# Transposes of the node stage by a detour through DRAM and VectorE, with the low halves made by GpSimd

### What does this kernel compute?

```python
h = jnp.maximum(_layernorm(x, axis=-1), 0.0)
x_src = (h @ W_src.T)          # per edge and per loop edge
a = softmax over the edges of a target of leaky_relu(x_src . att_src + x_dst . att_dst)
out = segment_sum(x_src[src] * a * edge_weight, dst) + bias
z = _layernorm(out + h, ln1_g, ln1_b)
ff = jax.nn.gelu(z @ ffn_W1.T + ffn_b1) @ ffn_W2.T + ffn_b2
return x + _layernorm(z + ff, ln2_g, ln2_b)
```

### What was edited?

From group 2 on h, and from group 1 on z, are no longer transposed by TensorE. SyncE stores the tile to a DRAM buffer (`h_rows`, `z_rows`) as rows of nodes, waits for the store, and loads it back in four transfers, each into 32 partitions, in pieces of 64 numbers, so that one VectorE transpose of 32x32 blocks over 128x1024 (`turn`, L1249) finishes the job into `h_t` or `z_t` in SBUF. ScalarE then casts all 1,024 columns in one instruction and GpSimd subtracts for the low half (L713, L717). The first groups keep TensorE's way with columns reordered. For the layout the 256 rows of w1, of the lift weights, of b1 and g1 are permuted, so their loads are cut into four each. Other moves: h is made one iteration earlier (`input_relu` for `i + 3` at m = 6), `lift_add` at the end of the iteration before, the statistics of y at the start, `z_hi` at m = 6; the accumulators of ffn2 alternate between `ps_a` and `ps_t`, which is free now; GpSimd's list is in another order. One message buffer less is loaded ahead (SB 18 for 19).

```diff
@@ SyncE
+            def quarters(n, tile, rows_n, stored_n, landed, turned, to):
+                wait_count(sp, landed, 64 * (n - 1))
+                sp.dma_start(rows_n[n % 2].rearrange("(t p) d -> p t d", p=P), tile).then_inc(stored_n, 16)
+                sp.wait_ge(stored_n, 16 * (n + 1))
+                wait_count(sp, turned, n)
+                for q in range(QS):
+                    sp.dma_start(to[SQ * q:SQ * q + SQ, :, :], rows_n[n % 2].rearrange("(j n) (q e) -> q n j e", n=SQ, q=QS)[q]).then_inc(landed, 16)
...
-                g, o = i + 4, i - 1
-                if g.exists(NG):
+                g, o, n, b = i + 4, i - 1, i + 1, i + 3
+                if g.exists(NG) and g.n >= NB:
                     load_nodes(g)
+                if n.exists(NG) and n.n >= 1:
+                    sp.wait_ge(z_ready, n.n + 1)
+                    quarters(n.n - 1, z, z_rows, z_stored, z_quarters, z_turned, zq)
+                if b.exists(NG):
+                    sp.wait_ge(nh_ready, TG * b.n + TG)
+                    quarters(b.n - 2, h[:, b.par, :, :], h_rows, h_stored, h_quarters, h_turned, hq)
@@ SyncE, the loads at the start (w_lift and g1 likewise)
-            sp.dma_start(w1, w1_t.rearrange("(k p) n -> p k n", p=P)).then_inc(hidden_in, 16)
-            sp.dma_start(b1_col, b1_cols).then_inc(hidden_in, 16)
+            for q in range(QS):
+                sp.dma_start(w1[quarter(q)], rows_of(w1_t, q)).then_inc(hidden_in, 16)
+                sp.dma_start(b1_col[quarter(q)], cols_of(b1, q), allow_slow_non_contiguous=True).then_inc(hidden_in, 16)
@@ GpSimd
+            def input_lo(a):
+                pool.wait_ge(nt_hi, KC * a.n + KC)
+                pool.tensor_tensor(xt[1][:, :, :], h_t, xt[0][:, :, :].bitcast(F32), ALU.subtract).then_inc(nt_lo, KC)
+            def z_rest(n):
+                pool.wait_ge(zt_hi, KC * n.n + KC)
+                pool.tensor_tensor(zt[1][:, n.par, :, :], z_t, zt[0][:, n.par, :, :].bitcast(F32), ALU.subtract).then_inc(zt_lo, KC)
@@ ScalarE (z_hi likewise)
             def input_hi(a):
                 wait_count(act, lifted, TG * a.n)
+                if a.n >= 2:
+                    act.wait_ge(h_turned, a.n - 1)
+                    act.copy(xt[0][:, :, :], h_t).then_inc(nt_hi, KC)
+                    return
...
                 for m in range(MF):
-                    if m == 0 and front and a.n > 2:
-                        input_relu(a)
                     if m == 2 and norm:
                         first_norm(n)
-                    if on:
-                        gelu(i, m)
-                    if m == 2 and front and on:
+                    if m == 4 and front:
                         input_hi(a)
-                    if m == 4 and norm:
+                    if m == 6 and b.exists(NG):
+                        input_relu(b)
+                    if m == 6 and norm:
                         z_hi(n)
+                    gelu(i, m)
@@ VectorE
+            def turn(n, landed, of, to, turned):
+                dve.wait_ge(landed, 64 * (n + 1))
+                dve.transpose(to.rearrange("p k n -> p (k n)"), of.rearrange("p j (k f) -> p k j f", k=KC)).then_inc(turned, 1)
@@ TensorE
-                    if m == 4 and norm:
+                    if m == 4 and norm and not on:
                         turn_z(n, front)
-                    if m == 2 and front and on:
-                        turn_input(a)
```

More of the change, by code:

```diff
@@ L91 @@
 MB = 4
-SB = 19
+SB = 18
 SBN = 4
@@ L141, in build @@
     s_weight = nc.dram_tensor("s_weight", (EP, 1), I32, kind="Internal").ap()
+    h_rows = [nc.dram_tensor(f"h_rows_{i}", (GR, D), F32, kind="Internal").ap() for i in range(2)]
+    z_rows = [nc.dram_tensor(f"z_rows_{i}", (GR, D), F32, kind="Internal").ap() for i in range(2)]
     x_tiles = x.rearrange("(p t) d -> p t d", p=P)
@@ L336, in load_ends, with by_quarter, by_half, acc @@
             eng.dma_start(fix_ends[c:NCH:2, :, :], sums[0:EP].rearrange("(j p c) d -> c j p d", p=P, c=2)[c][:, 0:P:P - 1, :]).then_inc(fix_in, 16)
+        def by_quarter(a):
+            return a.rearrange("p (q b f) -> p q b f", q=QS, b=KC)
+        def by_half(a):
+            return a.rearrange("p (b q f) -> p q b f", q=QS, b=KC)
+        def acc(i):
+            return ps_a if i.par == 0 else ps_t
         def node_buf(g):
@@ L520, in _ @@
             load_ends(sp, 0)
-            steps(sp, nodes, 0, NG + 1, *NODE_LOOP)
+            steps(sp, nodes, -1, NG + 1, *NODE_LOOP)
             sp.wait_ge(stored[0], 16 * ((NG + 1) // 2))
@@ L649, in first_residual @@
                 wait_count(pool, u_ready, 2 * (n.n - 1))
-                pool.tensor_tensor(res[:, n.par], z, wide(rows[:, 1:2, :], [P, TG, D]), ALU.mult).then_inc(res_part, 1)
+                if n.n == 0:
+                    for t in range(TG):
+                        ins = pool.tensor_tensor(by_quarter(res[:, n.par, t, :]), by_half(z[:, t, :]), by_quarter(rows[:, 1, :]), ALU.mult)
+                    ins.then_inc(res_part, 1)
+                else:
+                    pool.tensor_tensor(res[:, n.par], z, wide(rows[:, 1:2, :], [P, TG, D]), ALU.mult).then_inc(res_part, 1)
                 pool.wait_ge(res_part, n.n + 1)
                 pool.tensor_tensor(res[:, n.par], res[:, n.par], wide(rows[:, 2:3, :], [P, TG, D]), ALU.add).then_inc(res_ready, 1)
+            def input_lo(a):
[4 more added lines that the diff above has]
+                pool.tensor_tensor(zt[1][:, n.par, :, :], z_t, zt[0][:, n.par, :, :].bitcast(F32), ALU.subtract).then_inc(zt_lo, KC)
             def nodes(i):
-                o, n, g = i - 1, i + 1, i + 3
+                o, n, a, g = i - 1, i + 1, i + 2, i + 3
+                if n.exists(NG) and n.n > 0:
+                    input_residual(n)
                 if n.exists(NG):
                     first_rstd(n)
-                if n.exists(NG) and n.n > 0:
-                    input_residual(n)
+                if g.exists(NG) and g.n > 2:
+                    input_rstd(g)
+                if n.exists(NG):
+                    first_residual(n)
+                if a.n >= 2 and a.exists(NG):
+                    input_lo(a)
                 if o.exists(NG):
@@ L848, in ffn_scale @@
                 dve.tensor_tensor(rows[:, 2, :], rows[:, 2, :], rows[:, 5, :], ALU.add).then_inc(setup_step, 1)
-                for k in range(KC):
-                    dve.tensor_tensor(w_lift[:, k, k * P:(k + 1) * P], w_lift[:, k, k * P:(k + 1) * P], ident[:, :], ALU.add).then_inc(setup_step, 1)
+                for q in range(QS):
+                    for k in range(KC):
+                        p, c = slice(SQ * q, SQ * q + SQ), SQ * (KC * q + k)
+                        dve.tensor_tensor(w_lift[p, k, c:c + SQ], w_lift[p, k, c:c + SQ], ident[p, p], ALU.add).then_inc(setup_step, 1)
             def ffn_lo():
```

110 lines of the change are left out of this document (72 added, 38 removed).

### Where does the old version spend its time?

The page is one execution under the profiler, slowest core; times in us unless marked ns, Lnnn a source line. Parts: engine busy times, 40 slices in busy tenths (PEclk is TensorE's granted clock), DMA queues, the critical chain, the costliest instruction groups (busy, mean ns, idle before and its releaser), DMA issues.

```text
span 3309.0 us, 56922 instructions
## 1 busy us (share of the span) xinstructions
PE 3023.7 (91%) x19965; PEld 2745.1 (83%) x19965; DVE 2216.0 (67%) x6228; ACT 1804.1 (55%) x3373; POOL 1727.9 (52%) x1494
## 2 busy tenths in 40 slices
PE   4666636699999999999999999999999999999998
PEld 4656535598999999899999999899999999899997
DVE  5555566467676667677776766766667766766765
ACT  3445435455555555555555555555555555555554
POOL 5555553455555555555555555555555555555552
PEclk9888868899999999999999999999999999999999
DMA  5444346322222222211222222122222122122210
GB/s 142 94 99 102 90 109 210 81 58 58 58 58 58 58 58 58 58 58 58 58 59 59 59 59 59 58 60 61 62 63 59 58 58 58 58 58 58 58 46 26
DMA packets 86976, 228.72 MB, mean 69 GB/s; under 512 B 19353, under 2 KB 23487, under 8 KB 86692
## 3 DMA queue, kind: packets, MB, share of 16 engines
q0 software_dynamic: 31664, 78.07, 12.9%
q1 hardware_dynamic: 53803, 145.86, 12.2%
q10 hardware_dynamic: 1225, 1.15, 0.1%
HBM read 146.85 MB, written 78.20 MB: 68 GB/s over the span
## 4 chain that ended last, share of the span: by engine, by line
PE 74%; DVE 3%; issue 2%; ACT 2%; POOL 1%; DMA 0%; DVEq 0%; POOLq 0%; ACTq 0%
PE ps_f L1346 31%; PE ps_a L1361 11%; PE ps_a L1363 10%; PE ps_a L1362 10%; PE ps_x L1383 7%; PE ps_t L1393 2%; PE ps_t L1371 2%; DVE act_lo L1211 1%; ACT h L732 1%; DVE arena L1151 1%; ACT ps_f L758 1%; DVE n_stat L912 0%; POOL n_rstd L600 0%; ACT act_hi L757 0%; ACT arena L771 0%
## 5 line engine op out<-in xcount | busy, mean ns | idle before, releaser
L1211 DVE TENSOR_TENSOR act_lo<-ps_f,act_hi 128x512 fp32r<-128x512 f32 x784 | 539.8, 689 | 763.4 <-ACT ps_f L758 761.1
L757 ACT ACTIVATE act_hi<-ps_f,hidden_bias 128x512 fp32r<-128x512 f32 x784 | 537.3, 685 | 847.3 <-PE ps_f L1346 784.1
L1361 PE MATMUL ps_a<-ffn_hi,act_hi 128*128 128x256 f32 x3136 | 891.7, 284 | 4.4 <-DVE arena L1177 4.3
L1363 PE MATMUL ps_a<-ffn_hi,act_lo 128*128 128x256 f32 x3136 | 876.6, 280 | 0.0
L1362 PE MATMUL ps_a<-ffn_lo,act_hi 128*128 128x256 f32 x3136 | 874.9, 279 | 0.0
L1346 PE MATMUL ps_f<-zt_hi,ffn_hi 128*128 128x512 f32 x1568 | 623.9, 398 | 3.8 <-DVE act_lo L1211 1.9
L1361 PEld LDWEIGHTS ps_a<-ffn_hi,act_hi 128*128 128x128 f32 x3136 | 587.8, 187 | 43.5 <-issue 7.6
L1346 PE MATMUL ps_f<-zt_hi,ffn_lo 128*128 128x512 f32 x1568 | 619.7, 395 | 0.0
L1346 PE MATMUL ps_f<-zt_lo,ffn_hi 128*128 128x512 f32 x1568 | 619.6, 395 | 0.0
L1362 PEld LDWEIGHTS ps_a<-ffn_lo,act_hi 128*128 128x128 f32 x3136 | 589.3, 188 | 27.7
L1363 PEld LDWEIGHTS ps_a<-ffn_hi,act_lo 128*128 128x128 f32 x3136 | 588.7, 188 | 0.0
(11 more groups left out here) (230 smaller groups left out, 5477.8 us busy)
## 6 DMA issues: line engine op xcount, KB each, us to landing
xb<-in_x SPq DMA_DIRECT2D x98, 512.0 KB, 5.9
out<-arena SPq DMA_DIRECT2D x98, 512.0 KB, 5.1
msgs<-arena SPq DMA_DIRECT2D x49, 256.0 KB
arena<-msgs SPq DMA_DIRECT2D x49, 256.0 KB, 5.0
sums<-arena SPq DMA_DIRECT2D x49, 256.0 KB
arena<-sums,node_rows POOLq DMA_INDIRECT x392
xb<-in_x,arena POOLq DMA_INDIRECT x196
arena<-in_w_t SPq DMA_DIRECT2D x2, 1024.0 KB
```

The source lines that it names most:

```text
L757: act.activation(act_hi[:, m % AB, :], ps_f[:, m % 2, :], ACT.Gelu, bias=hidden_bias[:, m:m + 1]).then_inc(act_hi_ready, 1)
L1211: dve.tensor_tensor(act_lo[:, m % AB, :], ps_f[:, m % 2, :], act_hi[:, m % AB, :].bitcast(F32), ALU.subtract).then_inc(act_lo_ready, 1)
L1361: pe.matmul(to, act_hi[:, m % AB, cols], ffn2[0][:, m, :], start=(m == 0 and t % 2 == 0), stop=False, skip_group_check=True)
L1363: ins = pe.matmul(to, act_lo[:, m % AB, cols], ffn2[0][:, m, :], start=False, stop=(m == MF - 1), skip_group_check=True)
```

### What were the times without the change?

| what | value |
|---|---|
| median of 3 runs | 3292.64 us (3288.04 to 3309.37) |
| profiled execution, its own time | 3310.87 us |
| span of its instructions | 3309.0 us |
| TensorE busy, whole span | 3023.7 us, 91% |
| VectorE, ScalarE, GpSimd busy | 67%, 55%, 52% |
| DMA, moved | 228.72 MB, mean 69 GB/s |

### What did the forecast say?

TensorE was taken to bound the node stage; -178 us for transposes, +4 at the start and +10 for handshakes gave -164, from 3292.6 to about 3130 us. The 8-in-10 range was 3105 to 3310 us.

### Faster or slower?

New time over old: 0.9448, so faster.

The change takes the median from 3309.18 us (ten runs, beside those of the change) to 3125.52 us: a ratio of 0.9448, 95% interval 0.9418 to 0.9477. That is 184 us less, where 3130 us and 164 us less had been forecast. The profiled execution has a span of 3115.7 us.

A forecast was written before the change was run, and what follows sets the result against it.

The forecast's parts named there:

- The bound: Node stage, some 2,650 us: TensorE, busy 399 of 400 us, sets the time; no other engine reaches 75%.
- rival A: Node stage: TensorE stays the bound, 25.4 to 25.6 us a round, 3115 to 3145 us; chance 0.48.
- The sum: Whole kernel: -178 for transposes, +4 at the start, +10 for handshakes, giving -164 us.
- what the change removes: TensorE, node stage: two transpose blocks, 1.85 us a round over 96.5 rounds, 178 us, all on the path.
- Accumulators that alternate: ffn2 on TensorE: alternating accumulators remove a wait taken as near nothing.
- the price of the x block: TensorE, node stage: the eight transposes of x were priced at 0.98 us a round.
- The 10 us for handshakes: Node stage: 0.1 us a round added for handshakes of the longer chain, +10 us in all.
- The start: SyncE's 12 more load issues ahead of the line of targets: 0 to 8 us, taken as 4.
- The z chain: Node stage, z from store to GpSimd's subtraction: ends 24.1 us into the round, needed at 25.38, 1.2 us left.
- GpSimd's ring: GpSimd's list, node stage: some 21 of 25.4 us busy, subtraction of z done at 23.6 at the least.
- Rival B: Node stage: GpSimd operations hold up VectorE's transpose or finish; a round of 25.9 to 26.6, about 3203 us; chance 0.22.
- Rival D: Quarter loads, node stage: 256-byte pieces cost a gathered row's 0.088 us each; z at 26, about 3660 us; chance 0.20.

### Why was the prediction right, and where it was not?

**The bound and the likeliest case** held: rival A, TensorE without a wait, 25.33 us a round, just below the 25.4 to 25.6. The sum, -164 us, came out near the -184 of the medians, with three terms off.

**The term that was too small is what the change removes.** It was 1.85 us a round, 178 us; measured are 1.99, 192 us over 96.5 rounds. The step that failed reads "Accumulators that alternate take away a wait that was near nothing, since TensorE was busy 399 of 400 us". The wait was there, at the first weight load of ffn2, and the busy time of the matmuls does not show it. One accumulator costs 0.16 us a round, about 16 us in all. The kernel before has the same place, ahead of its first ffn2 block; its weight load, too, starts 0.12 us after the end of the first half of u (1726.11):

```profile
1725.30 1.03 PE L1371 MATMUL ps_t<-ident,h 128*128 128x128 f32 x8
1726.26 0.36 PE L1361 MATMUL ps_a<-ffn_hi,act_hi 128*128 128x256 f32 x1
1726.46 0.28 PE L1362 MATMUL ps_a<-ffn_lo,act_hi 128*128 128x256 f32 x1
...
1726.23 0.19 PEld L1361 LDWEIGHTS ps_a<-ffn_hi,act_hi 128*128 128x128 f32 x1
...
1725.43 1.28 DVE L1177 TENSOR_TENSOR arena<-ps_a,arena 128x512 f32<-128x512 f32 x2
```

The transposes and the matmul behind them are 0.96 and 0.20 from start to start. In the experiment with x on TensorE, where u is early, they are 0.79 and 0.20. So 0.17 of the 0.96 are the wait, and the block is 0.79 and the 0.08 by which 0.20 exceeds an ffn2 step. Two blocks of 0.87 make 1.74 of the 1.99; the rest is waiting, 0.17 in a round like this one and more in a few. I had booked 0.98 as the price of the x block.

**The 10 us for handshakes** of the longer chain were not there. They would have made the round longer than its matmuls, and its 25.33 us are no more than the 25.38 that the prediction added up for the blocks alone.

**The start** was right for the line: 4 us were taken, and it is cast 3.2 to 5.1 us later (29.4 to 31.3 against 26.17 in the earlier trace rows, three profiles). The experiment that loads it first takes that delay away; that it costs the whole 4 us is not shown.

**The first round** was in no term. The node stage became 186 us shorter, not 192; the first group lasts 30.9 us from its first gelu to that of the next, and 26.6 before. That nearly makes up the rest; its cause was not tried. The change alone does not set it: the same stretch is 27.5 with the line of targets first, and 26.0 with the low halves on VectorE and the residual moved.

**The z chain** ended where it was to end, 23.8 against 24.1, but not for the reasons given. The store took 2.9 us to landing, not the 5.1 of the output store, and the quarters were there at 14.1, not 19.3: two prices from the nearest rows that were both too high. The transpose waited in VectorE's list until 17.7 instead, and the subtraction in GpSimd's list, for the gathers that end at 21.36; the prediction had 21.2 for these, and had the cast of z come last. GpSimd's ring as laid out (23.6 at the least) is what sets the 23.8. The room is 1.5 us there, and some 6 us ahead of it at the landing, of which about 3.4 were shown to cost little. The transpose took 1.23 us for the 1.3 that were taken. Two prices too high and a wait in a list that the sum did not have made up for each other; that the end came so near is luck.

**Rival B** was right in the mechanism, but neither of its two victims is held up in the change. The transposes are not: that of x (1723.71 to 1724.94) lies across the end of L707 and the start of L709 and keeps its 1.23. The EPS operation is, 1.14 us for 0.17, but what waits for it has time. Finish can be, by 2.7 us, when a GpSimd operation lies there, and then a round grows by 0.17; in the change it lies beside the gathers. The Trainium skill's rule ("SBUF — State Buffer", section "SBUF: two separate sides"), an exclusive lock between a GpSimd operation and a VectorE operation with two SBUF inputs or a two-port mode, agrees with finish: it has two such inputs, 1.67 to 4.39 us, and the loser waits for the end of the whole GpSimd operation (that it had started first by the records is taken up below). The EPS operation, with one such input, would have to run in a two-port mode for it, which no row shows.

**Rival D** fell with the pieces. Between 1000 and 3000 us the hardware queue went from 10.0% for 77.03 MB to 43.2% for 248.48 MB. If the stores, half of the new 171 MB, cost by byte what that queue cost before, the loads are left with about 7,000 engine-us for 335,000 pieces: an estimate of 0.021 us each, where the forecast had a quarter of a gathered row, 0.022, and the rival 0.088. The row of the hardware queue before that this starts from:

```profile
q1 hardware_dynamic: 21149, 77.03, 10.0%
```

### What carries over to other kernels?

Where TensorE is busy 100% and bound, count its round from start to start and look at the weight loads: a result has to be there for the weight load, here 0.23 us ahead of its matmul. One that came 0.30 late for it cost 0.16 us a round, which the busy share of the matmuls and the matmuls' own waits did not show, and those of the weight loads did. Work that is taken off the bound engine is paid in full as long as the detour fits into a round; what is then to be checked is each in-order queue on the way (here VectorE's and GpSimd's, not the DMA that looked risky). When work is moved to GpSimd, look which VectorE operations with operands in SBUF come to lie beside it: moving one GpSimd operation was worth as much as moving all the subtractions.

### What did the runs show of the hardware that was not expected?

By the records the tile of finish that was held up had started (1719.6) before the GpSimd operation that held it up (1720.16), and it still lasted to the end of that one. Spans on GpSimd are rough, so which of the two was really first stays open; that a start ahead of it on the page does not protect an operation is what the row shows.

After 8.34 us of idling (z stored four times) the first six ffn1 matmuls took 2.73 us from the first to the first ffn2 matmul (2028.55 to 2031.28), instead of 1.40. The granted clock in that stretch is 0.50, the 1.2 GHz level; from 2032.10 to 2040 us it is 1.00 again, the 2.4 GHz level, at which the changed kernel stays from 1000 to 3000 us. The window (after PEld, DVE, ACT and POOL come clock, DMA share and GB/s):

```profile
2028.55:2031.28 2.73, 2.73 (x7) 2.18 (x8) 2.58 (x10) 0.00 (x0) 2.28 (x1) 0.50 0.77 264
```

So this wait of TensorE at the start of a round was paid again in the matmuls behind it, 1.33 us in the first six.
